# A gated graph network on one core: the last step in halves, the residual x added earlier in the last two steps, two store queues

**Trace summary.** The page is one execution under the profiler, slowest core; times in us unless marked ns, Lnnn a source line. Parts: engine busy times, 40 slices in busy tenths (PEclk is TensorE's granted clock), DMA queues, the critical chain, the costliest instruction groups (busy, mean ns, idle before and its releaser), DMA issues.

```text
span 444.1 us, 8289 instructions
## 1 busy us (share of the span) xinstructions
PE 424.2 (96%) x2502; PEld 213.4 (48%) x2502; DVE 340.8 (77%) x729; ACT 344.1 (77%) x614; POOL 333.7 (75%) x308
## 2 busy tenths in 40 slices
PE   3679999999999999999999999999999999999994
PEld 1234545455454545455554545455554545555551
DVE  4867788687878879787887879788887878776663
ACT  4758877888778887788878888788877888766763
POOL 2277688878798687977878787987779778786555
PEclk9999999999999999999999999999999999999998
DMA  6529843597426854288444865179642784335331
GB/s 242 119 42 210 199 97 96 121 192 183 99 91 170 217 113 117 71 195 213 88 118 109 200 164 117 71 160 228 131 118 71 184 208 82 94 96 117 74 71 71
DMA packets 120110, 59.51 MB, mean 134 GB/s; under 512 B 103456, under 2 KB 103584, under 8 KB 120096
## 3 DMA queue, kind: packets, MB, share of 16 engines
q1 hardware_dynamic: 119808, 58.74, 54.6%
q10 hardware_dynamic: 288, 0.59, 0.4%
HBM read 25.76 MB, written 8.39 MB: 77 GB/s over the span
## 4 chain that ended last, share of the span: by engine, by line
PE 91%; POOL 3%; DVE 3%; ACT 1%; DMA 1%; issue 0%; POOLq 0%; ACTq 0%; DVEq 0%
PE n_ps L258 9%; PE agg_ps L271 9%; PE n_ps L260 9%; PE n_ps L259 9%; PE z_ps L260 9%; PE r_ps L259 9%; PE r_ps L258 9%; PE z_ps L259 9%; PE r_ps L260 9%; PE z_ps L258 9%; POOL rstd L570 1%; POOL h L574 1%; DMA x_nat<-in_x 1%; ACT normed_ps L347 1%; POOL p_buf L606 1%; DVE stats L433 1%
## 5 line engine op out<-in xcount | busy, mean ns | idle before, releaser
L606 POOL TENSOR_TENSOR p_buf<-z_buf,h 128x512 f32<-128x512 f32 x96 | 121.7, 1267 | 6.3 <-ACT z_buf L382 6.3
L591 POOL TENSOR_TENSOR hT<-h,hT 128x512 f16<-128x512 f32 x64 | 74.1, 1158 | 64.2 <-ACT hT L377 64.2
L478 DVE SCALAR_TENSOR_TENSOR n_ps<-z_buf,n_ps 128x512 f32<-128x512 f32 x96 | 66.8, 696 | 56.6 <-ACT n_ps L385 55.8
L385 ACT ACTIVATE n_ps<-n_ps,w_raw 128x512 f32<-128x512 f32 x96 | 63.6, 662 | 38.0 <-PE n_ps L260 38.0
L369 ACT ACTIVATE r_buf<-r_ps,bias_rz 128x512 f32<-128x512 f32 x96 | 66.0, 687 | 21.9 <-PE r_ps L260 17.4
L483 DVE TENSOR_TENSOR h<-p_buf,n_ps 128x512 f32<-128x512 f32 x95 | 65.2, 687 | 19.1 <-POOL p_buf L606 16.9
L469 DVE TENSOR_TENSOR aggT<-agg_ps,aggT 128x512 f16<-128x512 f32 x96 | 65.9, 686 | 14.2 <-ACT aggT L364 12.5
L489 DVE SCALAR_TENSOR_TENSOR n_ps<-n_ps,bias_hn,r_buf 128x512 f32<-128x512 f32 x96 | 72.3, 753 | 0.0
L382 ACT ACTIVATE z_buf<-z_ps,bias_rz 128x512 f32<-128x512 f32 x96 | 65.6, 683 | 2.1 <-PE z_ps L260 0.6
L271 PEld LDWEIGHTS agg_ps<-adj,nat 128*128 128x128 f16 x768 | 51.2, 98 | 25.2 <-issue 2.9
L347 ACT ACTIVATE normed_ps<-x_nat,shift,rstd 128x128 f32<-128x128 f32 x128 | 57.6, 455 | 6.5 <-DVE shift L446 5.2
(11 more groups left out here) (59 smaller groups left out, 799.9 us busy)
## 6 DMA issues: line engine op xcount, KB each, us to landing
x_nat<-in_x SPq DMA_DIRECT2D x32, 256.0 KB, 3.0
adj_raw<-in_adj SPq DMA_DIRECT2D x32, 256.0 KB, 3.1
x_out<-in_x_t SPq DMA_DIRECT2D x32, 256.0 KB, 2.9
out<-x_out SPq DMA_DIRECT2D x32, 256.0 KB, 2.0
nat<-hT SPq DMA_TRANSPOSE x64, 3.1
hT<-nat SPq DMA_TRANSPOSE x32, 3.2
w_raw<-in_packed ACTq DMA_DIRECT2D x1, 384.0 KB, 5.0
w_raw<-in_packed ACTq DMA_DIRECT2D x1, 195.0 KB, 3.9
```

Source lines behind the costliest of these rows:

```text
L478: nc.vector.scalar_tensor_tensor(n_ps[:, p, :], z_buf[:, p, :], 1.0, n_ps[:, p, :], ALU.subtract, ALU.mult).then_inc(q_ready, 1)
L591: nc.gpsimd.tensor_tensor(hT[:, l + 1, j, 1, :], h32[:, l + 1, j, :], hT[:, l + 1, j, 0, :], ALU.subtract).then_inc(lo_ready, 1)
L606: made = nc.gpsimd.tensor_tensor(p_buf[:, p, :], z_buf[:, p, :], h32[:, l, j, :], ALU.mult)
```

**Starting point.**

| what | value |
|---|---|
| median of 3 runs | 447.28 us (446.3 to 447.56) |
| profiled execution, its own time | 446.25 us |
| span of its records | 444.1 us |
| TensorE busy | 424.2 us, 96% |
| ScalarE busy | 344.1 us, 77% |
| VectorE busy | 340.8 us, 77% |
| GpSimd busy | 333.7 us, 75% |
| chain that ended last | TensorE 91%, GpSimd 3%, VectorE 3% |

**Task.**

```python
h = jnp.maximum(_layernorm(x, axis=-1), 0.0)
A = (adj != 0).astype(x.dtype)
for i in range(3):
    m = jnp.einsum('bnd,de->bne', h, weight[i])
    aggr = jnp.einsum('bst,bsd->btd', A, m)
    gi = aggr @ w_ih.T + b_ih
    gh = h @ w_hh.T + b_hh
    i_r, i_z, i_n = jnp.split(gi, 3, axis=-1)
    h_r, h_z, h_n = jnp.split(gh, 3, axis=-1)
    r = sigmoid(i_r + h_r)
    z = sigmoid(i_z + h_z)
    n = tanh(i_n + r * h_n)
    h = (1.0 - z) * n + z * h
return x + h
```

**Change tried.** In the last step of all, everything from the product of r on is done in two halves of 256 columns. The second half of n lies in another PSUM tile (`normed_ps`), the second halves of z and of tanh go to `z_ps` and to `r_buf`, so that each operation of VectorE there reads at most one operand from SBUF. GpSimd makes z h and x + z h for the first half alone; VectorE makes the second half of both. In the step before it, x is added to z h as well, by GpSimd, and the separate addition after the state goes. SyncE's queue stores the first half of the last tile, ScalarE's queue the second.

```diff
 def final(kind, step):
     return kind == TAIL and step + 1 == 2 * STEPS
+def next_to_final(kind, step):
+    return kind == TAIL and step + 2 == 2 * STEPS
 def last_layer(step):
...
         first_h32_ready, zero_made = sem("first_h32_ready"), sem("zero_made")
         lo_ready, zh_made, p_ready, result_ready = sem("lo_ready"), sem("zh_made"), sem("p_ready"), sem("result_ready")
+        w_made, halves_made = sem("w_made"), sem("halves_made")
         block = ctx.enter_context(nc.Block())
+        def half(part):
+            return slice(part * (TILE // 2), (part + 1) * (TILE // 2))
+        def half_n(part):
+            return (n_ps[:, (STEPS - 1) % 2, :] if part == 0 else normed_ps)[:, half(part)]
         def steps_to(b, t):
             return b * STEPS + (t + 1)
...
             def store(kind, b, t):
                 j = layer_tile(t)[1]
-                if final(kind, t):
+                if final(kind, t) or next_to_final(kind, t):
                     sp.wait_ge(h_ready, steps_to(b, t))
                 else:
                     sp.wait_ge(result_ready, lasts_to(b, t))
-                sp.dma_start(out_dram[b + t // STEPS, j], x_out[:, j, :]).then_inc(out_stored[j], 16)
+                cols = half(0) if final(kind, t) else slice(0, TILE)
+                sp.dma_start(out_dram[b + t // STEPS, j][:, cols], x_out[:, j, cols]).then_inc(out_stored[j], 16)
             def slot(kind, b, t):
                 if new := due(X_LOAD_AT, kind, b, t):
...
                 slot(TAIL, batches - 2, t)
             for j in range(TILES):
-                sp.wait_ge(out_stored[j], 16 * batches)
+                sp.wait_ge(out_stored[j], 16 * (batches + (j + 1 == TILES)))
         @block.tensor
         def _(pe):
...
                 wait(pe, r_ready, steps_to(b, t - 1))
                 product(r_ps[:, :], whh, hT[:, l, j], 0, last=False)
-            def hidden_n(b, t):
+            def hidden_n(kind, b, t):
                 l, j = layer_tile(t)
                 wait(pe, h_ready, steps_to(b, t - 2))
-                product(n_ps[:, t % 2, :], whh, hT[:, l, j], 2)
+                if final(kind, t):
+                    for part in range(2):
+                        product(half_n(part), whh, hT[:, l, j, :, half(part)], 2)
+                else:
+                    product(n_ps[:, t % 2, :], whh, hT[:, l, j], 2)
             def slot(kind, b, t):
                 if live(kind, t):
...
                 if live(kind, t + 1):
                     hidden_r(b, t + 1)
-                if live(kind, t):
+                if final(kind, t):
+                    for part in range(2):
+                        pe.wait_ge(rgh_ready, steps_to(b, t) + part)
+                        product(half_n(part), wgi[:, l], agg[:, :, half(part)], 2, first=False,
+                                onto=True).then_inc(n_made, 1)
+                elif live(kind, t):
                     pe.wait_ge(rgh_ready, steps_to(b, t))
                     product(n_ps[:, t % 2, :], wgi[:, l], agg, 2, first=False, onto=True).then_inc(n_made, 1)
                 if live(kind, t + 1):
-                    hidden_n(b, t + 1)
+                    hidden_n(kind, b, t + 1)
             def fold(l):
                 nc.tensor.matmul(fold_ps[:, l % 2, 0:GATES * P], w_raw[:, W_AT + l * P:W_AT + (l + 1) * P],
...
             pe.wait_ge(wlo_ready, 1)
             hidden_r(0, 0)
-            hidden_n(0, 0)
+            hidden_n(HEAD, 0, 0)
             pe.wait_ge(wlo_ready, 2)
             slot(HEAD, 0, 0)
...
                 act.wait_ge(agg_made, steps_to(b, t))
                 nc.scalar.activation(aggT[:, t % 2, 0, :], agg_ps[:, :], ACT.Copy).then_inc(agg_hi_ready, 1)
+            def last_z_and_n(b, t):
+                act.wait_ge(z_made, steps_to(b, t))
+                for target, part in ((z_buf[:, t % 2, half(0)], 0), (z_ps[:, half(1)], 1)):
+                    nc.scalar.activation(target, z_ps[:, half(part)], ACT.Sigmoid,
+                                         bias=bias_rz[:, 1:2], scale=1 / WSCALE).then_inc(z_ready, 1)
+                for target, part in ((half_n(0), 0), (r_buf[:, (t - 1) % 2, half(1)], 1)):
+                    act.wait_ge(n_made, steps_to(b, t) + part)
+                    nc.scalar.activation(target, half_n(part), ACT.Tanh,
+                                         bias=bias_in, scale=1 / WSCALE).then_inc(n_ready, 1)
             def slot(kind, b, t):
                 if live(kind, t):
...
                 if live(kind, t + 1):
                     agg_hi(b, t + 1)
-                if live(kind, t):
+                if final(kind, t):
+                    last_z_and_n(b, t)
+                elif live(kind, t):
                     act.wait_ge(z_made, steps_to(b, t))
                     nc.scalar.activation(z_buf[:, t % 2, :], z_ps[:, :], ACT.Sigmoid,
...
             for t in range(LEAD, 2 * STEPS + 1):
                 slot(TAIL, batches - 2, t)
+            act.wait_ge(h_ready, steps_to(batches - 1, STEPS))
+            act.dma_start(out_dram[batches - 1, TILES - 1][:, half(1)],
+                          x_out[:, TILES - 1, half(1)]).then_inc(out_stored[TILES - 1], 16)
         @block.vector
         def _(dve):
...
                 nc.vector.tensor_tensor(aggT[:, t % 2, 1, :], agg_ps[:, :], aggT[:, t % 2, 0, :],
                                         ALU.subtract).then_inc(agg_lo_ready, 1)
+            def last_reset(b, t, part):
+                dve.wait_ge(r_ready, steps_to(b, t))
+                nc.vector.scalar_tensor_tensor(half_n(part), half_n(part), bias_hn[:, :], r_buf[:, t % 2, half(part)],
+                                               ALU.add, ALU.mult).then_inc(rgh_ready, 1)
+            def last_state(b, t):
+                l, j = layer_tile(t)
+                p = t % 2
+                first, second = half(0), half(1)
+                dve.wait_ge(z_ready, steps_to(b, t) + 1)
+                nc.vector.tensor_tensor(p_buf[:, p, second], z_ps[:, second], h32[:, l, j, second],
+                                        ALU.mult).then_inc(halves_made, 1)
+                dve.wait_ge(n_ready, steps_to(b, t))
+                nc.vector.scalar_tensor_tensor(half_n(0), z_buf[:, p, first], 1.0, half_n(0),
+                                               ALU.subtract, ALU.mult).then_inc(q_ready, 1)
+                dve.wait_ge(n_ready, steps_to(b, t) + 1)
+                nc.vector.scalar_tensor_tensor(half_n(1), z_ps[:, second], 1.0, r_buf[:, 1 - p, second],
+                                               ALU.subtract, ALU.mult).then_inc(q_ready, 1)
+                dve.wait_ge(q_ready, steps_to(b, t))
+                dve.wait_ge(p_ready, steps_to(b, t))
+                nc.vector.tensor_tensor(x_out[:, j, first], p_buf[:, p, first], half_n(0),
+                                        ALU.subtract).then_inc(h_ready, 1)
+                dve.wait_ge(q_ready, steps_to(b, t) + 1)
+                dve.wait_ge(xt_loaded[j], loads_to(b + t // STEPS))
+                nc.vector.tensor_tensor(half_n(1), x_out[:, j, second], half_n(1), ALU.subtract).then_inc(w_made, 1)
+                dve.wait_ge(w_made, 1)
+                dve.wait_ge(halves_made, 1)
+                nc.vector.tensor_tensor(x_out[:, j, second], p_buf[:, p, second], half_n(1), ALU.add).then_inc(h_ready, 1)
             def slot(kind, b, t):
-                if live(kind, t - 1):
+                if final(kind, t - 1):
+                    last_state(b, t - 1)
+                elif live(kind, t - 1):
                     l, j = layer_tile(t - 1)
                     p = (t - 1) % 2
...
                     nc.vector.scalar_tensor_tensor(n_ps[:, p, :], z_buf[:, p, :], 1.0, n_ps[:, p, :],
                                                    ALU.subtract, ALU.mult).then_inc(q_ready, 1)
+                    if final(kind, t):
+                        last_reset(b, t, 0)
                     dve.wait_ge(q_ready, steps_to(b, t - 1))
                     dve.wait_ge(p_ready, steps_to(b, t - 1))
-                    target = x_out[:, j, :] if final(kind, t - 1) else h32[:, min(l + 1, LAYERS - 1), j, :]
+                    target = x_out[:, j, :] if next_to_final(kind, t - 1) else h32[:, min(l + 1, LAYERS - 1), j, :]
                     nc.vector.tensor_tensor(target, p_buf[:, p, :], n_ps[:, p, :],
                                             ALU.subtract).then_inc(h_ready, 1)
                 if new := due(MOMENTS_AT, kind, b, t):
                     dve.wait_ge(stats_made, tiles_to(*new))
-                if live(kind, t):
+                if final(kind, t):
+                    last_reset(b, t, 1)
+                elif live(kind, t):
                     dve.wait_ge(r_ready, steps_to(b, t))
                     nc.vector.scalar_tensor_tensor(n_ps[:, t % 2, :], n_ps[:, t % 2, :], bias_hn[:, :],
...
                     nc.gpsimd.tensor_tensor(hT[:, l + 1, j, 1, :], h32[:, l + 1, j, :], hT[:, l + 1, j, 0, :],
```

(11 more changed lines are left out.)

**Forecast.** TensorE bounds the kernel as a whole, GpSimd its end. VectorE's end 0.4 us earlier and 0.2 to 0.3 from the store summed to 0.65 us saved: 446.6 us, range 445.7 to 447.5.

**Outcome.** Change in run time: -0.28%.

| what | before | after |
|---|---|---|
| median of 22 runs | 447.12 us | 446.47 us |
| mean of 22 runs | 446.94 us | 445.96 us |
| ratio of after to before | | 0.9972 (95% interval 0.9962 to 0.9982) |
| span of the profiled execution | 444.1 us | 442.7 us |

The ratio says 1.25 us faster (0.8 to 1.7), the means 0.98, the medians 0.65. The medians say least because the times of either kernel lie in two groups some 1.5 us apart, and both medians fall on the lower edge of the upper group; group against group the change is worth about 1.2 and 0.9 us.

A forecast was written before the change was run, and what follows sets the result against it.

The forecast's parts named there:

- What bounded the end: Last step: GpSimd multiplies z and h, adds x until 440.76; VectorE's last subtraction waits 1.16 us for it, ends at 441.55.
- The price of the moved x: Last step but one: x is added ahead of VectorE's subtraction; no wait counted, the 0.69 us subtraction running until 437.8.
- Where the limit went: Last step: the limit moves to VectorE and the second half, whose r product ends at 438.3 and tanh starts at 438.9.
- VectorE's operations in a row: End of the last step: after tanh at 439.4, four half operations of about 0.43 us each, ending at 441.15.
- a tanh of 128 columns: Last step: said to cost little less than a whole one, 0.455 against 0.66 us, so 0.5 was taken for half.
- the second half of the r product: Last step, VectorE: ends at 438.3, said to be 0.95 us later than the whole product before.
- The store: Last store, 128 instead of 256 KB: its 2.0 us to landing may give back 0.2 to 0.3 us.
- The forecast's case for a slower kernel: Last step: half operations keep nearly full fixed cost, VectorE ends near 442.3, ScalarE's queue lands slower: 448.7 us; slower, chance 0.06.
- Half operations near their full cost: Last step, in the slower case: each half operation keeps nearly its full fixed cost, the second half ends VectorE near 442.3.

**Why the direction and the range were right and the saving was sized too small.**

The main cause first: before the change the kernel's last 8 us hung on GpSimd, which added x for the step before and then ran two operations of 1.26 us on a whole tile of the last step, for which VectorE waited 1.16 us. The change takes that chain off the end, and VectorE's last operation ends 0.79 us sooner, counted from the start of the last sigmoid of r; the last store, half as long, gives some 0.26 more. Together 1.05 us of 447. Two lines of the timeline before, on which the points below rest: VectorE's subtraction of the step before, and GpSimd's addition of x for that step.

```profile
436.04 0.69 DVE L483 TENSOR_TENSOR h<-p_buf,n_ps 128x512 f32<-128x512 f32 x1
...
436.87 1.27 POOL L598 TENSOR_TENSOR x_out<-h,x_out 128x512 f32<-128x512 f32 x1 [1.52 <-DVE h L483]
```

- **What bounded the end.** The forecast named GpSimd, rightly. The wait of 1.16 us for GpSimd is gone after the change, and x + z h of the first half is there 0.21 us before it is wanted. Both parts are needed. With x moved in the last step but one and the last step left whole, VectorE ended only 0.11 us sooner and no change of the time was measured (ratio 0.9996, 0.9981 to 1.0012). With the halves and x not moved, VectorE waited 1.12 us for GpSimd again and ended 0.43 us later than before (ratio 0.9998, 0.9982 to 1.0013): GpSimd takes its operations in program order, and with a residual addition of 1.26 us in front its z h started 1.40 us after z was ready.
- **The price of the moved x.** The forecast put it at nothing, and in the whole change it was nothing, but not by itself. VectorE's subtraction of the step before must then wait until GpSimd has added x, at +0.84 us from the last sigmoid of r. In the change VectorE spends that time on the first half of the r product and starts the subtraction at +1.12 without a wait. With x moved and the last step whole it waited 0.85 us, and the r product started at +1.56 instead of +0.73. No run takes this order of VectorE's operations apart from the halves.
- **Where the limit went.** To VectorE and the second half, as forecast. The profile after shows it: the second half's r product starts only behind the 0.68 us subtraction of the step before, and from there the chain runs through TensorE, tanh and four half operations of VectorE without a wait for GpSimd.
- **The term that was mis-sized: VectorE's operations in a row.** The forecast laid them end to end and put VectorE's end at 441.15, +5.24 us from the last sigmoid of r; it came at +4.85. The durations were right (0.49 against 0.48 for a half r product, 0.42 against 0.43 for the others, 0.60 against 0.6 from the second half's r product to tanh, 0.47 against 0.5 for tanh). But in the profile after, an operation that does not need the one in front of it starts some 0.09 us before that one's recorded end: the subtraction at 436.68 behind an operation recorded until 436.77, the next product at 437.27 (437.36), the first result at 439.21 (439.30), the next at 439.54 (439.62). Four times, 0.35 us in all, nearly the whole miss of 0.39; another 0.03 is rounding, since 439.4 and four times 0.43 make 441.12. An operation that waits for the one in front starts 0.03 behind its end instead (439.99 after 439.96). The trace of before had it too: its r product starts at 436.64, while the subtraction in front of it, from 436.04 for 0.69 us, ran until 436.73.
- **Two readings of rows.** The 0.455 us that the forecast took for a tanh of 128 columns belong to the activation of the layer norm; the 0.5 for half a tanh, estimated from it, came out close (0.47 for 256 columns) all the same. And by the forecast's own rows the second half of the r product was to end 0.91 us behind the whole product before (437.39), not 0.95; the sum does not use this.
- **The store.** The forecast gave the halved last store 0.2 to 0.3 us; with one store of 256 KB put back the end came about 0.3 us later. The forecast's case for a slower kernel feared that ScalarE's queue is slower to land. With both halves on SyncE's queue the span ended 2.20 us behind VectorE, with ScalarE's queue 2.29, no more apart than the 0.1 us to which spans are given.
- **Half operations near their full cost** was the other part of that case. Not so: 0.42 us against 0.69 on VectorE, 0.73 against 1.26 on GpSimd; tanh came nearest, 0.47 against 0.66.
- **The time.** 446.47 us, forecast as 446.6. The ratio 0.9972 (0.9962 to 0.9982) lies just within the 0.3% that the forecast held likeliest, and its interval does not reach 1: small as it is, the gain is clear of the noise. That the medians moved by just the forecast 0.65 us is chance: the means moved by 0.98, and the chain from the last r by 1.05, some 0.4 more than forecast.
- **One SBUF operand for each of VectorE's operations**, which the change took care to keep to, paid nothing here. With the second half of z in SBUF, VectorE's z h read two operands from there and took 0.69 instead of 0.42 us, but it lay ahead of a wait for tanh, and VectorE ended at +4.85 all the same. The Trainium skill, page "SBUF — State Buffer", section "SBUF: two separate sides", says that of a VectorE operation with two SBUF inputs and a GpSimd operation that reads SBUF the one that starts first has the shared ports for the whole instruction. The trace agrees for this operation: it ended 0.28 us behind GpSimd's operation, which had begun 0.32 before it. A second VectorE operation with two SBUF inputs in that kernel began only 0.13 us before GpSimd's next operation ended, and took its usual 0.43.

**What to carry to other kernels.**

At the end of a kernel follow the last chain engine by engine and count from the last common point: a saving of 1 us in 447 is read there to 0.1 us, while the medians of the run times gave 0.65 and the ratio 1.25. An operation of a slow engine that falls into idle time in every other step can stand in front of the last one in its queue; shorten the last operation and clear its queue together, for here either alone gave nothing that could be measured. When such an operation is moved forward, look at who must now wait for it there. When laying VectorE's operations in a row, take the start-to-start distance from the trace, and tell those that wait for their neighbour from those that don't.

**What the runs showed of the hardware that was not expected.**

**VectorE's distances.** Two half operations in a row that do not depend on each other start 0.33 to 0.34 us apart, though each is recorded with 0.41 to 0.43; the one pair in which the second waits for the first starts 0.45 apart, in all five kernels with the halves. The Trainium skill, page "VectorE: DVE Perf Modes", section "The DRAIN you can't avoid", has it that in a row of eight copies a semaphore after each one cost nothing extra. No run here repeats that comparison, as each of these operations raises a semaphore; what goes with the 0.11 to 0.12 us is that the second operation waits for the one in front of it.

**TensorE's clock near the start.** The windows of two profiles near 30 us differ (columns: stretch and its length, then busy time and count of TensorE, its weight loads, VectorE, ScalarE, GpSimd, then granted clock, DMA share and GB/s). The changed kernel:

```profile
28.00:30.00 2.00, 0.52 (x3) 0.29 (x4) 1.81 (x5) 1.22 (x3) 0.51 (x1) 1.00 0.00 0
30.00:32.00 2.00, 2.00 (x11) 0.89 (x10) 1.74 (x5) 1.78 (x4) 1.87 (x2) 1.00 0.03 6
32.00:34.00 2.00, 2.00 (x17) 1.12 (x15) 1.77 (x7) 1.98 (x5) 0.60 (x1) 1.00 0.90 191
```

The kernel with x moved alone, which does nothing else than the one before at this place:

```profile
28.00:30.00 2.00, 0.50 (x3) 0.27 (x4) 1.79 (x5) 1.20 (x3) 0.49 (x1) 1.00 0.00 0
30.00:32.00 2.00, 2.00 (x8) 0.79 (x7) 1.74 (x5) 1.43 (x3) 1.89 (x2) 0.65 0.02 4
32.00:34.00 2.00, 2.00 (x10) 0.92 (x8) 1.38 (x3) 1.50 (x3) 0.00 (x0) 0.50 1.02 189
```

In both, TensorE is busy only 0.5 us between 28 and 30 us. In one the granted clock stays at full speed (1.00, 2.4 GHz) behind that, in the other it falls to half (0.50, 1.2 GHz between 32 and 34 us). The profile of the kernel with two SBUF operands shows such a fall as well (0.59, then 0.56). The first store is issued at 66.1 and 66.3 us in these two profiles, at 64.4 to 64.7 in the other five, so the fall goes with 1.4 to 1.9 us at the start that have nothing to do with the change. Why the clock fell in one profile and not in the other, after nearly the same work, stays open.
